# Two-stage products of 64 rows side by side, x transposed in two halves of the rows, constants third in one queue

### What is the reference?

```python
x = LN(x + L0(x, H, adj))     # hypergraph attention
x = LN(x + L1(x, adj))        # graph attention
x = LN(x + L2(x, adj))        # Chebyshev convolution, weights by node
x = LN(x + L3(x, adj))        # 2 x: relu((adj @ z) @ w)

# L0, its head: a softmax over nodes for each of the 64 hyperedges
h = x @ W
s = leaky_relu(h @ a_node, 0.2)
alpha = softmax(where(H.T > 0, s, NEG), -1)
agg = einsum('ben,bnf->bef', alpha, h)
he = elu(agg)
# ... then, for each node, a softmax over its hyperedges of tanh(he @ fcW + fcb) @ av

# L1
Q = x @ Wq + bq; K = x @ Wk + bk; V = x @ Wv
score = softmax(einsum('bnc,bmc->bnm', Q, K), axis=1)
out = relu((score @ adj) @ V)

# L2: A0 = I, A1 = adj, A2 = 2 adj adj - I
w = einsum('nd,dkio->nkio', embedding, weight)
out = einsum('bnki,nkio->bno', stack(A_k @ x), w) + embedding @ bias
```

### What does the change do?

Five things are changed.

- x transposed arrives as 128 rows of 512 (features of nodes 0 to 511, then of nodes 512 to 1023) instead of 64 rows of 1024. Its first products take either the upper or the lower 64 rows of the array, alternately; the weights they use are doubled in the rows, and the early weight load grows from 324 to 388 columns.
- In `scores(i)` and `top_term(t)` the low-order product of each half has 64 rows, the two halves on different rows of the array. Buffers change for it: KH and KL full, QHL holding Q's high and low parts.
- The load of the constants moves from ScalarE's queue to SyncE's, behind HNAT.
- The mask HMR is made in one operation of 128 rows, after LGN, and the fillers WARM_EXP come ahead of the cumulative sum; WARM_START goes from 13 to 11.
- On VectorE, HE1 comes ahead of the two AGM operations; on ScalarE, AEX comes ahead of TG.

```diff
--- before.py
+++ after.py
@@ -29,7 +29,7 @@
-WARM_START, WARM_WS, WARM_MAX, WARM_EXP, WARM_HE = 13, 1, 3, 6, 4
+WARM_START, WARM_WS, WARM_MAX, WARM_EXP, WARM_HE = 11, 1, 3, 6, 4
...
@@ -44,7 +44,7 @@
 W_HT = W_CAT + XC
-W_A = W_HT + F
+W_A = W_HT + P
 W_EARLY = W_A + P + 2
...
@@ -143,7 +143,8 @@
-        XT = page(0)[0:F, :]
...
+        XT = page(0)[:, 0:HALF]
         HM = page(1)
...
@@ -170,7 +171,7 @@
         BIAS = sb("BIAS", [D, F])
-        WSB = sb("WSB", [F, P])
+        WSB = sb("WSB", [P, P])
         PN = sb("PN", [P, NT])
...
@@ -222,9 +223,10 @@
         KQL = nc.alloc_sbuf_tensor_at("KQL", [P, 2 * P], F32R, offset=arena_at + 4 * (6 * N + HALF))
-        KHL = rounded("KHL", 1, [P, N])
-        QH = rounded("QH", 2, [P, N])
-        QL = rounded("QL", 10, [P, N])
+        KH = rounded("KH", 1, [P, N])
+        KL = rounded("KL", 10, [P, N])
...
+        QHL = rounded("QHL", 2, [P, N])
         XHL = rounded("XHL", 16, [P, NT, 2 * F])
...
@@ -449,6 +451,7 @@
                 sp.dma_start(HNAT[:, :, :].rearrange("p t e -> p (t e)"), h_nat).then_inc(hn_in, 16)
+                sp.dma_start(CN[:, :], consts).then_inc(cn_in, 16)
                 sp.dma_start(HM[E:P, :], h_tr[E:P, :]).then_inc(ht2_in, 16)
...
@@ -481,18 +484,21 @@
                 pe.wait_ge(early_in, 16)
-                pe.matmul(PS[0:F, 4, 0:P + 2], wt(W_HT, F, F), wt(W_A, P + 2, F), start=True, stop=True).then_inc(ws_ready, 1)
+                pe.matmul(PS[:, 4, 0:P + 2], wt(W_HT, P, F), wt(W_A, P + 2, F), start=True, stop=True).then_inc(ws_ready, 1)
                 keep_clock_early(WARM_WS, 0)
...
                 for h in range(2):
-                    pe.matmul(PS[:, 6 + h, :], WSB[:, :], XT[:, half(h)], start=True, stop=True).then_inc(s_ready, 1)
+                    r = slice(F * h, F * h + F)
+                    pe.matmul(PS[:, 6 + h, :], WSB[r, :], XT[r, :], start=True, stop=True).then_inc(s_ready, 1)
...
                 pe.wait_ge(wx_out, 1)
-                for t in range(NT):
...
+                for t in (0, 4, 1, 5, 2, 6, 3, 7):
                     at = (t % 2) * XC
-                    ins = pe.matmul(PS[:, t // 2, at:at + XC], XT[:, tile(t)], wt(W_CAT, XC, F), start=True, stop=True)
+                    r = slice(F * (t // HT), F * (t // HT) + F)
+                    ins = pe.matmul(PS[:, t // 2, at:at + XC], XT[r, tile(t % HT)], WT[r, W_CAT:W_CAT + XC], start=True, stop=True)
                 ins.then_inc(hx_ready, 1)
...
@@ -500,12 +506,12 @@
+                keep_clock_early(WARM_EXP, 7)
                 pe.wait_ge(tri_ready, 1)
...
                 ins.then_inc(cum_ready, 1)
-                keep_clock_early(WARM_EXP, 7)
...
@@ -710,8 +716,11 @@
                             pe.wait_ge(q_out, h + 1)
-                        pe.matmul(s_banks(i)[:, h, :], KHL[:, tile(i)], QH[:, half(h)], start=True, stop=False)
-                        ins = pe.matmul(s_banks(i)[:, h, :], KHL[:, tile(i)], QL[:, half(h)], start=False, stop=True)
+                        pe.matmul(s_banks(i)[:, h, :], KH[:, tile(i)], QHL[:, half(h)], start=True, stop=False)
...
+                    for h in range(2):
+                        r = slice(F * h, F * h + F)
+                        ins = pe.matmul(s_banks(i)[:, h, :], KL[r, tile(i)], QHL[r, half(h)], start=False, stop=True)
                     ins.then_inc(s1_ready, 1)
...
@@ -816,7 +825,8 @@
                     for h in range(2):
-                        ins = pe.matmul(y_bank(t, h), R2[:, tile(t)], WL[:, 2, half(h)], start=False, stop=True, skip_group_check=True)
+                        r = slice(F * h, F * h + F)
+                        ins = pe.matmul(y_bank(t, h), R2[r, tile(t)], WL[r, 2, half(h)], start=False, stop=True, skip_group_check=True)
                     ins.then_inc(y_ready, 1)
...
@@ -878,7 +888,6 @@
                 act.dma_start(WT[:, 0:W_EARLY], weights[:, 0:W_EARLY]).then_inc(early_in, 16)
-                act.dma_start(CN[:, :], consts).then_inc(cn_in, 16)
...
@@ -915,8 +924,8 @@
                 act.wait_ge(tt_ready, 1)
+                act.activation(AEX[:, :], TT[:, F:2 * F], ACT.Exp, bias=minus_one).then_inc(aex_done, 1)
                 act.activation(TG[:, :], TT[:, :], ACT.Copy).then_inc(tg_high, 1)
-                act.activation(AEX[:, :], TT[:, F:2 * F], ACT.Exp, bias=minus_one).then_inc(aex_done, 1)
                 act.wait_ge(heT_ready, 1)
...
@@ -994,12 +1003,12 @@
                     act.wait_ge(k_ready, h + 1)
-                    act.activation(KHL[:, half(h)], PS[:, K_BANK[h], :], ACT.Identity, bias=wt(W_BK, 1)).then_inc(k_high, 1)
+                    act.activation(KH[:, half(h)], PS[:, K_BANK[h], :], ACT.Identity, bias=wt(W_BK, 1)).then_inc(k_high, 1)
...
                     act.wait_ge(q_ready, h + 1)
-                    act.activation(QH[:, half(h)], PS[:, 4 + h, :], ACT.Identity, bias=wt(W_BQ, 1)).then_inc(q_high, 1)
+                    act.activation(QHL[:, half(h)], PS[:, 4 + h, :], ACT.Identity, bias=wt(W_BQ, 1)).then_inc(q_high, 1)
                 act.wait_ge(spread_sum, 2 * A_X1 + 1)
...
@@ -1047,7 +1056,7 @@
                     act.activation(B2[:, half(h)], PS[:, 7 if h else 2, :], ACT.Copy, scale=2.0)
-                    act.activation(R2[:, half(h)], PS[:, 7 if h else 2, :], ACT.Copy).then_inc(r2_high, 1)
+                    act.activation(R2[:, half(h)], PS[:, 7 if h else 2, :], ACT.Copy, scale=2.0).then_inc(r2_high, 1)
...
@@ -1165,12 +1174,11 @@
                 dve.wait_ge(ws_ready, 1)
-                dve.tensor_copy(WSB[:, :], PS[0:F, 4, 0:P]).then_inc(ws_out, 1)
-                dve.tensor_copy(WT[0:F, W_CAT + P:W_CAT + XC], PS[0:F, 4, P - 1:P + 1]).then_inc(wx_out, 1)
+                dve.tensor_copy(WSB[:, :], PS[:, 4, 0:P]).then_inc(ws_out, 1)
+                dve.tensor_copy(WT[:, W_CAT + P:W_CAT + XC], PS[:, 4, P - 1:P + 1]).then_inc(wx_out, 1)
...
                 link(dve, dve.tensor_scalar(LIM[0:E, :], HM[0:E, :], 0.0, OUT_E, ALU.is_le, ALU.mult))
-                dve.tensor_scalar(HMR[0:E, :], HM[0:E, :], 0.0, None, ALU.is_gt).then_inc(hm_ready, 1)
                 dve.wait_ge(s_ready, 2)
...
@@ -1188,12 +1196,12 @@
                 dve.tensor_tensor(LGN, LGN, PS[:, 6, 384:384 + E].unsqueeze(1).broadcast_to([P, NT, E]), ALU.subtract).then_inc(lg_ready, 1)
+                dve.wait_ge(ht2_in, 16)
+                dve.tensor_scalar(HMR[:, :], HM[:, :], 0.0, None, ALU.is_gt).then_inc(hm_ready, 1)
                 dve.wait_ge(high, S_XW + 1)
...
                                   bits(XWHL[:, :, 0:F]).rearrange("p (a t) f -> p a t f", t=2), ALU.subtract).then_inc(low, 1)
-                dve.wait_ge(ht2_in, 16)
-                link(dve, dve.tensor_scalar(HMR[E:P, :], HM[E:P, :], 0.0, None, ALU.is_gt))
...
+                dve.wait_ge(hm_ready, 1)
                 dve.wait_ge(cum_ready, 1)
...
@@ -1206,11 +1214,11 @@
                 select(0)
+                dve.wait_ge(aex_done, 1)
+                dve.scalar_tensor_tensor(HE1[:, :], AEX[:, :], 1.0, TT[:, F:2 * F], ALU.min, ALU.max).then_inc(he_ready, 1)
                 link(dve, dve.tensor_scalar(AGM[:, :], TT[:, F:2 * F], -1.0, None, ALU.add))
...
                 link(dve, dve.tensor_tensor(AGM[:, :], AGM[:, :], wt(W_GE, F), ALU.mult))
-                dve.wait_ge(aex_done, 1)
-                dve.scalar_tensor_tensor(HE1[:, :], AEX[:, :], 1.0, TT[:, F:2 * F], ALU.min, ALU.max).then_inc(he_ready, 1)
                 dve.wait_ge(tg_high, 1)
...
@@ -1367,13 +1375,14 @@
                     dve.wait_ge(k_high, h + 1)
-                    dve.scalar_tensor_tensor(KHL[F:P, half(h)], PS[F:P, K_BANK[h], :], WT[F:P, W_BK:W_BK + 1], bits(KHL[F:P, half(h)]),
+                    dve.scalar_tensor_tensor(KL[:, half(h)], PS[:, K_BANK[h], :], wt(W_BK, 1), bits(KH[:, half(h)]),
                                              ALU.add, ALU.subtract).then_inc(k_out, 1)
...
                     dve.wait_ge(q_high, h + 1)
-                    dve.scalar_tensor_tensor(QL[:, half(h)], PS[:, 4 + h, :], wt(W_BQ, 1), bits(QH[:, half(h)]),
+                    r = slice(0, F) if h else slice(F, P)
+                    dve.scalar_tensor_tensor(QHL[r, half(h)], PS[r, 4 + h, :], WT[r, W_BQ:W_BQ + 1], bits(QHL[r, half(h)]),
                                              ALU.add, ALU.subtract).then_inc(q_out, 1)
...
@@ -1527,9 +1536,9 @@
-    put(W_CAT, np.concatenate([a["L0_gnn_W"], a["L0_gnn_W_ind"]], 1))
...
-    put(W_HT, a["L0_gnn_W"].T)
+    put(W_CAT, twice(np.concatenate([a["L0_gnn_W"], a["L0_gnn_W_ind"]], 1), 0))
...
+    put(W_HT, twice(a["L0_gnn_W"].T, 1))
     put(W_A, np.tile(a["L0_gnn_a_node"][:, None], (1, P)))
...
@@ -1561,7 +1570,10 @@
     }
-    in_maps = [{"in_x_nat": by_partition(a["x"][c]), "in_x_tr": np.ascontiguousarray(a["x"][c].T), **shared} for c in range(CORES)]
+    def by_halves(x):
+        return np.ascontiguousarray(np.concatenate([x.T[:, 0:HALF], x.T[:, HALF:N]], 0))
...
```

(1 more changed line is left out.)

### What did one profiled run look like?

The page is one execution under the profiler, slowest core; times in us unless marked ns, Lnnn a source line. Parts: engine busy times, 40 slices in busy tenths (PEclk is TensorE's granted clock), DMA queues, the critical chain, the costliest instruction groups (busy, mean ns, idle before and its releaser), DMA issues.

```text
span 157.9 us, 2298 instructions; the slowest of 8 cores (155.5 to 157.9 us)
## 1 busy us (share of the span) xinstructions
PE 142.1 (90%) x782; PEld 105.7 (67%) x782; DVE 104.9 (66%) x274; ACT 80.9 (51%) x188; POOL 39.7 (25%) x52
## 2 busy tenths in 40 slices
PE   6998799989999979989999988999989999979940
PEld 5675594878876658767754416688868889758830
DVE  0058967999797865964898536825734878972183
ACT  3016598577754425626779734424447876023102
POOL 0032700505435560000049770030000752000000
PEclk9999999999999999999999999999999999999997
DMA  5999982000000009100000000000000000000001
GB/s 80 190 207 390 369 313 79 0 4 0 0 2 0 10 0 346 57 2 0 0 0 4 0 0 0 0 4 0 0 4 2 2 0 0 0 2 4 0 0 66
DMA packets 2880, 8.44 MB, mean 53 GB/s; under 512 B 352, under 2 KB 736, under 8 KB 2864
## 3 DMA queue, kind: packets, MB, share of 16 engines
q1 hardware_dynamic: 2576, 7.81, 16.1%
q10 hardware_dynamic: 288, 0.43, 1.3%
HBM read 7.97 MB, written 0.26 MB: 52 GB/s over the span
## 4 chain that ended last, share of the span: by engine, by line
PE 56%; DVE 21%; DMA 11%; ACT 4%; issue 3%; POOL 1%; SPq 1%; DVEq 0%
PE PS L416 12%; PE PS L812 6%; DMA arena<-in_l_weights 6%; DMA HNAT<-in_h_nat 5%; PE PS L535 4%; PE PS L724 3%; PE PS L713 3%; PE PS L616 3%; PE PS L600 3%; PE PS L551 3%; PE PS L816 2%; PE PS L714 2%; PE PS L819 2%; PE PS L532 2%; PE PS L842 2%
## 5 line engine op out<-in xcount | busy, mean ns | idle before, releaser
L474 PE MATMUL PS<-ADJH,ONR 128*128 128x512 f32 x59 | 18.1, 428 | 0.2 <-DVE LN_V L295 0.2
L1058 ACT ACTIVATE arena<-PS,WT 128x64 f32<-128x64 f32 x56 | 12.3, 333 | 5.1 <-PE PS L819 5.1
L474 PEld LDWEIGHTS PS<-ADJH,ONR 128*128 128x128 f32 x59 | 10.3, 188 | 4.1 <-issue 1.3
L1387 DVE TENSOR_REDUCE NMX<-PS 128x1 f32<-128x1024 f32 x8 | 9.8, 1221 | 2.7 <-PE PS L714 2.7
L1104 POOL TENSOR_TENSOR arena<-arena,CC 128x512 f32<-128x512 f32 x8 | 8.3, 1042 | 12.4 <-DVE arena L1257 12.4
L1015 ACT ACTIVATE arena<-PS,NMX 128x1024 f32<-128x1024 f32 x8 | 8.9, 1114 | 3.6 <-DVE NMX L1387 3.6
L535 PE MATMUL PS<-TG,OH 128*128 128x128 f32 x72 | 10.1, 262 | 0.0
L535 PEld LDWEIGHTS PS<-TG,OH 128*128 128x128 f32 x72 | 9.6, 190 | 0.0
L478 PE MATMUL PS<-TSB 128*128 128x512 f32 x23 | 8.2, 508 | 1.3 <-DVE TSB L1164 1.3
L1155 POOL TENSOR_TENSOR arena<-arena 128x128 f32<-128x128 f32 (+1 forms) x10 | 3.9, 390 | 21.7 <-DVE arena L1455 21.3
L551 PE MATMUL PS<-XWHL,ADJH 128*128 128x130 f32 x63 | 8.6, 279 | 0.7 <-ACT ADJH L891 0.7
(11 more groups left out here) (270 smaller groups left out, 335.9 us busy)
## 6 DMA issues: line engine op xcount, KB each, us to landing
RAW<-in_adj_tr SPq DMA_DIRECT2D x8, 512.0 KB, 13.9
arena<-in_l_weights SPq DMA_DIRECT2D x1, 1536.0 KB, 9.2
arena<-in_h_tr SPq DMA_DIRECT2D x2, 256.0 KB, 8.8
WT<-in_weights SPq DMA_DIRECT2D x1, 386.0 KB, 10.4
CN<-in_consts ACTq DMA_DIRECT2D x1, 257.0 KB, 6.8
arena<-in_x_tr SPq DMA_DIRECT2D x1, 256.0 KB, 6.0
HNAT<-in_h_nat SPq DMA_DIRECT2D x1, 256.0 KB, 8.5
XN<-in_x_nat SPq DMA_DIRECT2D x1, 256.0 KB, 17.9
```

Source lines behind the costliest of these rows:

```text
L474: pe.matmul(PS[:, bank, :], ONR[:, :], ADJH[:, 0, 0:HALF], start=True, stop=True)
L1058: ins = act.activation(PR[t][:, HALF + d * F:HALF + (d + 1) * F], PS[:, YPAIR[t % len(YPAIR)][1], d * F:(d + 1) * F], ACT.Copy, scale=wt(W ...
L1387: dve.tensor_reduce(NMX[:, i:i + 1], s_banks(i), AX.XY, ALU.max, negate=True).then_inc(max_ready, 1)
```

### What were the times without the change?

| what | value |
|---|---|
| time, median of 3 runs | 164.18 us (159.26 to 165.08) |
| profiled execution: its own time, its span | 159.71 us, 157.9 us |
| PE, share of the span | 90% |
| DVE, ACT, POOL | 66%, 51%, 25% |
| chain that ended last | PE 56%, DVE 21%, DMA 11%, ACT 4% |
| load of the constants (257.0 KB), issued by ACT, issue to landing | 6.8 us |
| mean granted TensorE clock of the cores | 0.986 to 0.994 |

### Did it help?

Slower: a run takes 4.0% more time than it did.

The changed kernel takes 165.81 us (median of 4 runs, 165.69 to 166.01). Against the kernel before it is slower: ratio 1.0401, 95% interval 1.0375 to 1.0427. Executions that count as slow (164.18 and 165.08 us before, 165.72 us of the changed kernel) are left out of the ratio, which is why it is larger than that of the medians, 165.81 to 161.85 us.

A forecast was written before the change was run, and what follows sets the result against it. It took HNAT's landing, GpSimd's mask, then VectorE to bound L0's head, and TensorE L1's later tiles and L2's big products. Savings of 1.0 + 0.75 + 0.4 + 0.9, about 3.1 us off 159.7 us, gave 156.6 us, range 154.0 to 161.0 us.

The forecast's parts named there:

- The sum: Whole kernel: 1.0 and 0.75 us in the head, 0.4 us in L1, 0.9 us in L2, about 3.1 us saved.
- that spread: Whole kernel: the times before spread over 5.8 us, so the range reaches further up than down.
- The step on the head: Head of L0: HNAT landing about 1 us sooner gives 1.0 us; HE1 not waiting for the AGM operations gives 0.75 us.
- half a sentence: L0 after HE1: other work, the loads of adj too, may take back some of the gain; no size given.
- would take 0.23: L2: each low-order pair goes from 0.45 to 0.23 us; of 8 x 0.23 = 1.8 us, 0.9 us counted.
- The way to the other side: 16 pairs each cost 0.2 us more than they save, later constants delay ScalarE's copies: about 163 us; slower 0.06.

### Why was the prediction wrong?

I predicted 156.6 us, in a range of 154.0 to 161.0 us; the kernel took 165.81 us and is 4% slower. Two steps failed. The sum took every core at full clock, as in the profiled execution of the kernel before, and had no term for a falling clock; that is the main cause, some 5 of the 6.4 us lost. And the side-by-side pairs of low-order products, which were to save 1.3 us, cost 2.4 us. On the profiled execution seven cores ended at 157.1 to 158.9 us, and one, at half clock from 29.6 to 43.3 us, at 163.9 us; in the three others two to six cores ended at 163.0 to 164.2 us.

- **The clock.** The changed kernel left TensorE idle for up to 1.26 us at about 26 us, where before the gap was at most 0.26 us. With five filler products put in front of that wait alone, the time fell to 160.72 us, and one execution of eleven had a core that fell for long. With one ScalarE operation moved in the kernel before, which gave TensorE a gap of 0.65 us at the same place, the time rose from 160.55 to 166.1 us; every execution had fallen cores, and in the profiled one four of eight ran at half clock from about 29 us to 43 us. So a gap there is enough, and taking it away removes most of the loss.

  In the Trainium skill, the page "TensorE: Matmul & The Clock Gate", section "Part 1: The HAM clock gate (the "warmup" mystery)", says that a monitor sets the array's clock by how busy TensorE has been of late. The traces agree in that the fall came behind idle time; what followed they show otherwise, with a granted clock of 0.50 for 12 us in which PE was busy 3.00 of every 3.00 us.

  Why one core falls and another doesn't stays open. With the gap put into the kernel before, all eight had 0.64 to 0.66 us. The profiled execution of the kernel before had a gap of 0.45 to 0.75 us at 15 to 17 us on all eight cores, ahead of products on adj, and no core fell.

  The kernel before falls too, only less often: on one chip 2 of its 13 executions took 165.45 and 166.68 us, with cores at mean clocks of 0.935 to 0.939. Its 164.18 and 165.08 us, known ahead of the prediction, look the same, but the clocks of their cores are not on record. I took that spread as a reason for a wider range, and not as a second level that the change could make the usual one; the range ended at 161.0 us, below both.
- **Where the gap came from.** The step on the head, 1.0 us from an earlier HNAT and 0.75 us from an earlier HE1, had its mechanism right: GpSimd's wait for HNAT ended at 8.0 us instead of 9.9 us (medians over the cores), and the products for the small sums started at 20.6 us instead of 22.6 us. What each of the two moves gave by itself no run shows. What I put into half a sentence, that the loads of adj may take some of it back, took back nearly half: 1.1 us were left at the end of L0, since ScalarE now waited for adj (0.79, 0.18 and 0.31 us on the slowest core) and with it TensorE. I looked at what the faster head gains, not at what TensorE does while it waits. A second gap, of 0.66 to 1.46 us, opened ahead of the cumulative sum at 12 to 14 us. The mask was moved behind the logits, and the six fillers moved ahead of this wait did not last until it came; that the move made the gap is read from the waits, and no run undid it alone. With the constants back in ScalarE's queue, three cores fell behind this gap, and the time stayed at 165.92 us. The early gap and the later one both have to be closed.
- **The pairs.** The failing step of the sum is "would take 0.23": a pair was to cost as much as one full product, less a share for changes of shape, and to save 0.4 us in L1 and 0.9 us in L2. A pair took 0.43 us against 0.45 us for two full products, and the full products behind it took 0.2 us more (six in 1.60 us, before in 1.36 us). L1 became 0.8 us longer and L2 1.6 us. With the pairs alone in the old kernel the ratio was 1.0169 (1.0144 to 1.0194). The rows of the kernel before held the price: 0.43 us for the first full product after products on half the columns, 0.23 us for the next. I read it and still charged only 0.9 us for the eight pairs of L2, 0.11 us each, where about 0.4 us each came.

  The two products do overlap: on a core at full clock in L2 they show 0.50 us together, 0.39 us being the length of one. But the weight load of the first one (L829) does not run ahead; it starts with its product, after the weight loader was idle for 0.36 us, and so does the next full one (L821), after 0.25 us. Before, the load at the same place (L819) started at 122.51 us and its product at 122.74 us, and the loader shows no idle time. After, then before:

```profile
122.11 0.41 PEld L825 LDWEIGHTS PS<-WH,B 128*128 128x128 f32 x2
122.89 0.18 PEld L829 LDWEIGHTS PS<-WL,R 64*128 64x128 f32 x2 [0.36 <-issue]
123.32 0.77 PEld L821 LDWEIGHTS PS<-WH,B 128*128 128x128 f32 x4 [0.25 <-issue]
```

```profile
122.51 0.41 PEld L819 LDWEIGHTS PS<-WL,R 128*128 128x128 f32 x2
122.97 0.87 PEld L812 LDWEIGHTS PS<-WH,B 128*128 128x128 f32 x4
```

  The Trainium skill's page "TensorEngine Tiling (Array Packing)", section "Key Properties", says that changing the tiling mode drains TensorE; this trace agrees, with about 0.2 us on each side of the pair.
- **The way to the other side.** I gave 163 us for pairs that lose 0.2 us each, 3.2 us, and constants that hold ScalarE back. The pairs lost 2.4 us; the rest of the loss came from the clock, which this rival did not have. The later constants did no visible harm on most cores. But on core 6 of the changed kernel TensorE waited 0.50 us for them at 10 us, and that is the one core of this execution that fell near 15 us, with 1.09 us at the cumulative sum behind it. The two cores that fell near 15 us once the later gap had its fillers had waited for the constants too, 0.28 and 0.47 us, and one that waited 0.56 us did not fall there.

The account, for a core at full clock: 1.1 us gained in L0, 0.8 us and 1.6 us lost, 1.3 us longer; then 5 us from the slowest of the other cores to the fallen one. That makes some 6.3 us, against 165.81 minus 159.4 us (the mean of before's 159.26 and 159.52 us), 6.4 us. With the gap filled, 160.72 us is these 1.3 us above the 159.4 us; the kernel before took 160.55 us beside it, but with cores 0 to 3 at mean clocks of 0.971 to 0.984. With the gap filled and the pairs undone cores 4 to 7 ended at 154.9 to 155.5 us, but the time, 159.97 us (158.54 to 164.5), was too scattered to tell a gain from none.

### What carries over to other kernels?

When a change makes the work ahead of a transfer faster, ask what TensorE does while the transfer is still late: here a new wait of 0.65 to 1.3 us cost 5 us of half clock, and only on some cores, so look at the clock of every core first. If the times of a kernel stand on two levels, 159 and 165 us here, find out what the upper one is before you change anything. For products of 64 rows beside each other count both changes of shape, about 0.2 us each here, against the one product that a pair of 512 columns saves (0.23 us); a run of many pairs between two changes would share that cost, which no run here tried. Fillers cover a wait only as long as they last: six of them left 0.66 us or more open ahead of the cumulative sum.

### What did the runs show of the hardware?

- After one gap a core stayed at half clock for some 14 us, though TensorE was busy in every stretch in between (3.00 of 3.00 us from 30 to 42 us), and came back by itself.
- Gaps of the same length, 0.65 us, on eight cores made four of them fall. In the changed kernel a core with 1.26 us did not fall where one with 1.23 us did.
- A side-by-side pair of 64-row products of 512 columns takes 0.43 us between full products, two full ones 0.45 us.
- In the changed kernel one core (6) fell for about 3.5 us only, near 15 to 18.5 us, and ended at 158.9 us.
- On one chip the cores of one die ran L2 at a granted clock of 0.91 to 0.96 in two kernels (the changed one with the pairs undone, and the same with the gap filled), and the four others at 1.00; nothing was tried on this.
